# Graph network on one core: in the first pass, two pair sums share a PSUM bank, and VectorE adds both at the slot of the second

**Profiler page.** The page is one execution under the profiler, slowest core; times in us unless marked ns, Lnnn a source line. Parts: engine busy times, 40 slices in busy tenths (PEclk is TensorE's granted clock), DMA queues, the critical chain, the costliest instruction groups (busy, mean ns, idle before and its releaser), DMA issues.

```text
span 2880.2 us, 65257 instructions
## 1 busy us (share of the span) xinstructions
PE 2491.8 (87%) x16634; PEld 2153.4 (75%) x16634; DVE 2210.3 (77%) x7019; ACT 1844.8 (64%) x4152; POOL 1725.2 (60%) x1791
## 2 busy tenths in 40 slices
PE   1677777778989979898989999999999999999996
PEld 0344444447988959898888788887888878999996
DVE  3988788886666368898887677777777767999998
ACT  4777666766766778788876544454445546666665
POOL 1537666666666144777663137777777741777773
PEclk9799999999999999999999999999999999999998
DMA  4245444546655524545443235555455536555554
GB/s 114 68 168 196 175 177 179 198 177 221 221 199 211 197 81 128 149 146 162 146 146 97 88 96 149 149 149 149 133 149 148 147 98 195 157 157 165 153 161 136
DMA packets 192135, 441.98 MB, mean 153 GB/s; under 512 B 36899, under 2 KB 141596, under 8 KB 181229
## 3 DMA queue, kind: packets, MB, share of 16 engines
q10 hardware_dynamic: 89260, 262.00, 25.7%
q0 software_dynamic: 61824, 143.75, 18.1%
q1 hardware_dynamic: 40704, 32.19, 3.7%
HBM read 315.68 MB, written 120.61 MB: 151 GB/s over the span
## 4 chain that ended last, share of the span: by engine, by line
PE 64%; DVE 12%; ACT 7%; issue 6%; DMA 3%; ACTq 3%; SPq 2%; POOL 2%; DVEq 1%; POOLq 0%
PE ps L1301 25%; PE ps_high L1292 13%; PE ps L1231 7%; PE ps_high L1301 5%; ACT tab_area L890 5%; PE ps_high L1248 4%; PE ps L1211 3%; PE ps_high L1243 3%; DVE tab_area L1796 2%; POOL rows L705 2%; PE ps_high L1385 1%; DVE acc L1872 1%; DMA rows<-table,edge_src 1%; ACTq L436 1%; ACTq L464 1%
## 5 line engine op out<-in xcount | busy, mean ns | idle before, releaser
L705 POOL DMA_INDIRECT rows<-table,edge_src x1636 | 1621.7, 991 | 814.9 <-SPq L602 444.8
L1301 PE MATMUL ps<-tab_area,acc 128*128 128x129 f32 (+2 forms) x7056 | 1058.8, 296 | 39.7 <-DVE acc L1874 18.7
L1301 PEld LDWEIGHTS ps<-tab_area,acc 128*128 128x128 f32 x7056 | 941.2, 194 | 79.0 <-DVE acc L1874 21.0
L890 ACT ACTIVATE tab_area<-ps_high x992 | 491.7, 496 | 233.2 <-PE ps_high L1248 180.7
L999 ACT ACTIVATE step<-xbuf,rows 128x128 f32 x925 | 357.0, 394 | 431.8 <-PE ps_high L1292 302.3
L1292 PE MATMUL ps_high<-rows,weights 128*128 x2596 | 555.6, 326 | 68.9 <-DVE weights L1840 30.3
L1292 PEld LDWEIGHTS ps_high<-rows,weights 128*128 128x128 f32 x2596 | 427.2, 193 | 118.2 <-DVE weights L1840 35.6
L1853 DVE TENSOR_TENSOR acc_area<-acc_area,ps_high 128x258 f32 (+1 forms) x933 | 341.0, 365 | 134.3 <-PE ps_high L1292 124.9
L1243 PE MATMUL ps_high<-no_cells 128*128 128x392 f16 (+1 forms) x992 | 293.5, 296 | 86.8 <-ACT tab_area L890 64.7
L1782 DVE TENSOR_TENSOR xbuf<-xbuf,ps 128x128 f32 x572 | 161.6, 283 | 235.3 <-PE ps L1211 184.6
L1248 PE MATMUL ps_high<-tab_area 128*128 128x392 f16 x992 | 334.5, 339 | 0.0
(11 more groups left out here) (324 smaller groups left out, 3107.9 us busy)
## 6 DMA issues: line engine op xcount, KB each, us to landing
acc<-counts ACTq DMA_DIRECT2D x112, 1120.0 KB
counts<-tab_area ACTq DMA_DIRECT2D x62, 1568.0 KB
acc_area<-counts ACTq DMA_DIRECT2D x20, 1568.0 KB
rows<-table,edge_src POOLq DMA_INDIRECT x1636
table<-tab_area SPq DMA_DIRECT2D x6, 903.0 KB, 5.0
table<-acc SPq DMA_DIRECT2D x7, 448.0 KB, 5.8
table<-tab_area SPq DMA_DIRECT2D x6, 455.0 KB, 4.0
table<-tab_area SPq DMA_DIRECT2D x6, 448.0 KB, 3.0
```

The costliest lines, as they stand in the source:

```text
L705: nc.gpsimd.indirect_dma_start(rows[:, t % UNROLL, 0:row_floats[k]], None, tables[k], bass.IndirectOffsetOnAxis(ap=edge_src[:, t:t + 1], a ...
L890: ins = act.activation(c_cells[:, bass.ds(count_at[m % QUAD], NODE_TILES, step=PART // WINDOW), :], ps_high[:, bass.ds(done_at[m % QUAD], ...
L1301: ins = nc.tensor.matmul(dense_sum(k, j), gate_blocks[:, n % S_RING, j * PART:(j + 1) * PART], table[:, h, 0:WIDTH[k]], start=(h == 0 and ...
```

**Starting point.**

| | before |
|---|---|
| time, median of three runs | 2877.97 us |
| time of the profiled execution | 2882.07 us |
| its span | 2880.2 us |
| PE busy in the span | 2491.8 us (87%) |
| DVE busy | 2210.3 us (77%) |
| ACT busy | 1844.8 us (64%) |
| POOL busy | 1725.2 us (60%) |
| L1211, pair matmuls of the first pass, first and last start | 151.9 and 970.1 us |
| L1782, additions of the first pass, first and last start | 152.7 and 1020.0 us |

**Computes.**

```python
def _gcn_conv(x, src, dst, ew, W, b, n):
    h = x @ W
    ...
    deg = jax.ops.segment_sum(w, d, num_segments=n)
    dinv = jnp.where(deg > 0, jax.lax.rsqrt(deg), 0.0)
    norm = dinv[s] * w * dinv[d]
    out = jax.ops.segment_sum(h[s] * norm[:, None], d, num_segments=n)
    return out + b
...
h = _gcn_conv(embedding, src, dst, ones_e, W1, b1, n)
h = h / jnp.maximum(nrm, 1e-12)
ev = _edge_encoder(h, src, dst, We1, be1)
na = _node_encoder(h, src, dst, ev, Wn1, bn1, n)
ev2 = _edge_encoder(na, src, dst, We2, be2)
g = _node_encoder(na, src, dst, ev2, Wn1, bn1, n)
out = _gcn_conv(g, src, dst, ev2, W2, b2, n)
```

**Change tried.** Pair sums m and m+1 (m even) now lie side by side in one PSUM bank, so two banks hold four sums. VectorE does nothing but the loads and one-hot matrices at the slot of an even pair; at the slot of the odd one it waits for that matmul and adds both sums. An even matmul waits until the additions of the two sums that lay in its bank before are done; an odd one has no wait of its own. The numbers of additions that TensorE waits for are recounted for the new order, those for the dense sums too.

```diff
--- before.py
+++ after.py
@@ -471,14 +471,18 @@
                 half_i[0:1, at:at + 1], engines=[engine], min_val=0, max_val=top,
                 skip_runtime_bounds_check_because="tiles of the ring of edges")[1][0]
 
-        def pair_sum(m):
-
-            slot = next(s for s in range(-1, QUAD * TURNS) if m < pairs_at(s + 1))
-            return m + sum(sum_slot(t) < slot for t in range(FIRST_TILES))
+        def two_sum(m):
+
+            slot = next(s for s in range(-1, QUAD * TURNS) if (m | 1) < pairs_at(s + 1))
+            return (m | 1) + sum(sum_slot(t) < slot for t in range(FIRST_TILES))
 
         def tile_sum(t):
 
-            return t + pairs_at(sum_slot(t) + 1)
+            return t + pairs_at(sum_slot(t) + 1) // 2 * 2
+
+        def pair_sums(m):
+
+            return ps[m // 2 % FIRST_BANKS][:, m % 2 * PART:(m % 2 + 1) * PART]
 
         def tiles_before(k):
             return sum(PASS_TILES[:k])
@@ -1208,11 +1212,12 @@
                     if m % QUAD == 0:
                         pe.wait_ge(weights_ready, q + 1)
                         pe.wait_ge(tiles_landed[0], first_pass.needs[q % 2] & NUMBER)
-                    ins = nc.tensor.matmul(ps[m % FIRST_BANKS][:, 0:FEAT], weights[:, m % (2 * QUAD), :],
-                                           rows[:, bass.ds(first_pass.slots[u], 1), 0:FEAT].rearrange("p o f -> p (o f)"), start=True, stop=True)
-                    if m >= FIRST_BANKS:
-
-                        ins._wait_ge(pairs_added, pair_sum(m - FIRST_BANKS) + 1)
+                    ins = nc.tensor.matmul(pair_sums(m), weights[:, m % (2 * QUAD), :],
+                                           rows[:, bass.ds(first_pass.slots[u], 1), 0:FEAT].rearrange("p o f -> p (o f)"), start=True, stop=True,
+                                           skip_group_check=True)
+                    if m >= 2 * FIRST_BANKS and m % 2 == 0:
+
+                        ins._wait_ge(pairs_added, two_sum(m - 2 * FIRST_BANKS) + 1)
                     ins.then_inc(pairs_done[0], 1)
                     if u == 2 and m + 2 * QUAD < PASS_PAIRS[0]:
                         first_pass.slots_next = load_eight(TEN, 1, turn + 1, UNROLL - 1)
@@ -1802,8 +1807,10 @@
                         load_nodes(m + 2 * QUAD)
                     if m == 0:
                         v.wait_ge(sums_begun, 2)
-                    v.wait_ge(pairs_done[0], m + 2)
-                    add(node_of(m), ps[m % FIRST_BANKS][:, 0:FEAT])
+                    if m % 2 == 1:
+                        v.wait_ge(pairs_done[0], m + 2)
+                        add(node_of(m - 1), pair_sums(m - 1))
+                        add(node_of(m), pair_sums(m))
 
                 first_pass.sums = 0
                 load_nodes, node_of = quad_loader(VEC, (0, SPARE))
```

**Estimate beforehand.** The prediction took short rings between engines, none full, to bound the first pass, with waits mostly over TensorE and ScalarE's copy. Keeping 12 of 22.2 us of TensorE idle gave 2878 - 12 = 2866 us, range 2848 to 2883.

**Effect.** The edit hardly moved the run time (-0.28%).

| | before | after |
|---|---|---|
| time, median (range) of the runs timed together | 2876.58 us (2870.99 to 2880.44, 6 runs) | 2867.54 us (2866.15 to 2871.15, 6 runs) |
| ratio, 95% interval | | 0.9972 (0.996 to 0.9984) |
| time of the profiled execution | 2882.07 us | 2870.87 us |
| its span | 2880.2 us | 2869.0 us |
| mean granted clock of TensorE over the span | 0.972 | 0.973 |

The profiled execution of before took 2882.07 us, a little more than any of the six runs, so the two profiles lie 11.2 us apart. The change moves lines down by up to five: L1211 is now L1215, L1243 L1248, L1248 L1253, L1231 L1236, L890 L894, L1782 L1787, L1793 L1798 and L1796 L1801. A line number therefore has to be read with its kernel.

A forecast was written before the change was run, and what follows sets the result against it.

The forecast's parts named there:

- the stage is bounded by short rings: First pass, 150 to 1020 us: no engine is full; TensorE, VectorE and ScalarE hold each other up through short rings.
- This should nearly go: Pair matmuls, first pass: TensorE's 22.2 us idle for VectorE's additions should nearly vanish, a little over half kept as time.
- VectorE's bursts of one-hot matrices: First pass: VectorE adds late because bursts take about 2.0 us, an L1775 of 681 ns possibly following, against 283 ns per addition.
- nearly always: Pair matmuls: two sums of lead don't always cover a VectorE burst, four nearly always do.
- The wait before the dense pieces stays: Dense pieces L1231: TensorE's 13.4 us wait for the dense sum's own addition, in its own bank, stays.
- The wait for ScalarE grows: Counting matmuls: TensorE's 64.7 us wait for ScalarE will grow, as TensorE arrives earlier and meets the same copies.
- VectorE's 184.6 us of waiting is slack: VectorE's 184.6 us wait for pair matmuls L1211 is slack of an engine that is ahead; its fall buys nothing.
- The later passes keep their times: After the first pass: the change ends there, and the later passes keep their times.
- The sum: Whole kernel: 2878 - 12 = 2866 us; chances 0.54 faster, 0.33 within 0.3%, 0.13 slower.
- The opposite case: Paired additions behind a burst delay dense sums or one-hot matrices; some 60 pairs costing 0.2 us make 2890 us; slower: 0.13.

**Why the prediction was right in time, and wrong in one term.**

The main cause of the gain: with four sums in two banks, TensorE may go on with pair matmuls while VectorE is busy with a burst of one-hot matrices and the additions come late. TensorE's wait for additions before pair matmuls fell from 22.2 to 11.8 us, the times that a weight load of these matmuls was held by an addition from 55 (42.1 us) to 16 (17.3 us), the stage in which the counts are made from 833.6 to 819.8 us, and the median from 2876.58 to 2867.54 us. With all of VectorE's stops put back and the four sums kept, the kernel took 2870.14 us, 0.9971 of the kernel before, the same gain; with the late additions kept and the four sums taken away it took 2925.91 us, 1.0159, as an even matmul then waits for an addition that is made only after the odd matmul just ahead of it. So the gain needs the room, and the late additions by themselves cost 47 us. A third experiment gave room without late additions: with one PSUM region fewer for the counts, a kernel with two banks of one sum took 2923.26 us and one with three banks 2916.88 us, in the same direction but not clear of noise. Not separated is whether a part of the gain comes from odd matmuls having no wait at all any more.

Point by point:

- That the stage is bounded by short rings between TensorE, ScalarE and VectorE: this held. ScalarE's copies grew from 17.0% to 21.4% of the chain. Taking one of the five count regions away cost 42 us.
- "This should nearly go", of the 22.2 us that TensorE waited for additions: the step that failed. 11.8 us stayed. That VectorE's bursts of one-hot matrices cause these waits did hold: in the traces all 55 held loads before, and all 16 after, came free right behind a burst, with at most additions and a weight matrix in between. But four sums don't "nearly always" cover a burst. By the prediction's own account an even matmul waits for addition m-3, so the lead where TensorE waits went from two sums to three, not to four; even with eight sums in two banks 7.4 us were left.
- The wait before the dense pieces stays: 13.4 us became 14.3, in a bank of its own that the change doesn't touch.
- The wait for ScalarE grows: 64.7 us became 70.7, in the direction forecast. That TensorE then met the same copies fits this, and no run tests it by itself.
- VectorE's 184.6 us of waiting is slack: it fell to 117.0 us, with four sums to a bank to 88.3 us, and that last step brought no time that the runs can tell. Putting the stops back cost nothing that they can tell. This held.
- The later passes keep their times: from the last addition of the first pass to the end it was 1860.2 us and is 1859.4. This held.
- The sum: 12 us forecast, 9.0 us in the medians, and 2866 us against 2867.54. The prediction gave 0.54 to faster and 0.33 to within 0.3%; at 0.28% the gain is clear of noise, and still falls in the second. The sum took a little over half of a row that was to vanish. The row lost 10.4 of its 22.2 us, and TensorE's idle time in the counting stage fell by 6.4 us, its busy time by 7.2. The busy time, and the row of held weight loads, which fell by 24.8 us, stood in no term. That the sum came out near is in part luck.
- The opposite case, two additions together delaying dense sums or one-hot matrices, for 2890 us: not seen. The wait of the counting matmuls for the one-hot matrices L1796 was 1.4 us and is 0.6.

What of the 7.2 us of busy time is the clock? In the profiled pair of executions the second counting matmul, all of one shape, takes on average 335 ns after and 339 before, at a granted clock of 0.98 and 0.97 in that stage:

```profile
L1253 PE MATMUL ps_high<-tab_area 128*128 128x392 f16 x992 | 331.0, 335 | 0.0
...
L1215 PE MATMUL ps<-rows,weights 128*128 x1104 | 228.6, 289 | 38.8 <-issue 25.3 <-DVE xbuf L1787 11.8
```

Those 4 of 339 ns are 1.2%, which of 688.5 busy us would be 8 (an estimate). So in this one pair the clock has its part, up to all of the 7.2 us. It doesn't explain the measured gain: 17 runs of the kernel before had a mean granted clock of 0.9728 and a mean time of 2879.1 us, and the 8 runs with the stops put back 0.9729 and 2869.9 us, 9.2 us less at the same clock. How those 9 us divide between idle time of TensorE and short stalls hidden in its busy time isn't settled.

On PSUM in general, the Trainium skill, page "Perfetto Trace Analysis", section "Matmuls", advises to rotate independent matmul groups through different banks, so that emptying one overlaps the next matmuls. The traces agree as far as they go: late additions in two banks of one sum, where that overlap is mostly gone, cost 47 us, and with a third bank in the kernel with four count regions the median was 6.4 us lower, with intervals that overlap.

**What to carry to other kernels.**

Where a producer waits for a consumer that works in bursts, look at the depth of the ring before the consumer's number of stops: depth gained 9 us here, fewer stops brought nothing, and late additions at the old depth lost 47 us. Batch the consumer only together with more room, and don't count on a wait to go: here half of it stayed, behind the same bursts. Count the lead at the instruction that waits, not the sums that fit. Price it with the stage's length in both traces, and read the row of the weight loads beside that of the matmuls, since the matmuls' own row names only a part of what a short ring costs.

**What the runs showed of the hardware.**

- In the traces, TensorE's busy time isn't a constant of its matmuls: the same matmuls of the counting stage were busy for 688.5 us before and 706.8 us with late additions and no room, at the same mean of 339 ns for a counting matmul.
- An addition that comes late shows at the weight load before it shows at the matmul: before, 55 loads of pair matmuls were held for 42.1 us, and 30 matmuls for 22.2 us; with late additions and no room 147 for 93.1 us, and 74 for 47.1 us.
- The time of one kernel goes with the mean granted clock: over the 17 runs of the kernel before, from 2873.16 us at 0.975 to 2884.93 us at 0.971, a straight line falls by about 2 us for each 0.001. An effect of 9 us needs the clocks beside the times.
